# Edge features of a graph kernel's first message stage computed one stage earlier, with gathers that add to the row buffers

### What does this kernel compute?

```python
def _L1_gnn_ref(node_features, edge_index, edge_features, msg_W1, msg_b1, msg_W2, msg_b2, ...):
    src, dst = edge_index[0], edge_index[1]
    h_src = node_features[src]
    h_dst = node_features[dst]
    msg_in = jnp.concatenate([h_src, h_dst, edge_features], axis=-1)
    h = jax.nn.silu(msg_in @ msg_W1 + msg_b1)
    messages = h @ msg_W2 + msg_b2
    aggregated = jax.ops.segment_sum(messages, dst, num_segments=node_features.shape[0])
    ...
```

### Which lines change?

In `send` the records are transposed in pairs of tiles, a column of ones is put in by the scale and bias of ScalarE's copy, TensorE multiplies each tile by the 50 edge rows of `msg_W1` and the bias, ScalarE copies the result (128x1024 a group) out of PSUM and issues its store to a new DRAM array `feats`. To free PSUM, the banks `psK` and `psX` become single, and of the marks' 1,568 columns the last 32 are summed after the loop. In `edge1` the record loads, their transposes and the edge-feature matmuls go; SyncE loads `feats` into the row buffers, now eight, and GpSimd's gathers add the source rows to them (`compute_op=ALU.add`).

```diff
 def send_phase(nc, S, a):
     with Phase(nc, "send") as ph:
-        DEEP, G, MQ = 8, 4, 4
-        MW = TE // MQ
+        DEEP, G, MQ, MW, NM, KM = 8, 4, 3, 512, NT // 16, 8
+        MAIN = MQ * MW
+        REST = TE - MAIN
+        H, NE, EP, NF = 2 * D, 50, 64, 4
...
-        hotc = ph.sbs("hotc", 2, [P, TE], BF16)
+        hotc = ph.sbs("hotc", 2, [P, MAIN], BF16)
+        restp = ph.sbs("restp", 2, [P, KM, P], BF16)
+        restc = ph.sbs("restc", 2, [P, KM, REST], BF16)
...
-        psK = [ph.bank(f"psK{k}") for k in range(2)]
-        psX = [ph.bank(f"psX{k}") for k in range(2)]
+        we = ph.sb("we", [P, H])
+        half = ph.sb("half", [P, 2])
+        own = ph.sb("own", [P, 2])
+        eT = ph.sbs("eT", 2, [P, 2, P])
+        fe = ph.sbs("fe", NF, [P, 2, 2, H])
+        psK, psX, psE = (ph.bank(n) for n in ("psK", "psX", "psE"))
+        psF = ph.ctx.enter_context(nc.psum_tensor("send_psF", [P, 2, 2 * H], F32))
...
+                wait(sp, s_T[b], r)
                 wait(sp, s_sent[b], r * 16 * G)
                 sp.dma_start(pl[b][:], rec[:, bass.ds(g * G, G), :]).then_inc(s_rec[b], 16)
...
+            for i in range(NM // KM):
+                wait(v, s_used, i - 1)
+                m = slice(i * KM, (i + 1) * KM)
+                v.tensor_tensor(restp[i % 2][:], S.iota[:].rearrange("p (k n) -> p k n", k=1).to_broadcast([P, KM, P]),
+                                over(S.mark_p[:, m], KM, P), ALU.is_equal)
+                v.tensor_tensor(restc[i % 2][:], col[:, MAIN:].rearrange("p (k n) -> p k n", k=1).to_broadcast([P, KM, REST]),
+                                over(S.mark_c[:, m], KM, REST), ALU.is_equal).then_inc(s_restv, 1)
...
         @block.scalar
         def _(act):
-            def step(s, g, b, r):
-                act.wait_ge(s_X[b], r + 1)
-                wait(act, s_sent[b], r * 16 * G)
-                act.activation(row[b][:], psX[b % 2][:, :].rearrange("p (k d) -> p k d", k=G),
-                               ACT.Copy).then_inc(s_row[b], 1)
-            runs(GT, [0], DEEP, act, step)
+            act.wait_ge(s_own, 4)
+
+            def step(s, g, b, r):
+                if s == 0:
+                    act.wait_ge(s_F[b], r + 1)
+                    wait(act, s_kept[b % NF], (r * (DEEP // NF) + b // NF) * 16)
+                    act.activation(fe[b % NF][:], psF[:, :, :].rearrange("p k (q c) -> p q k c", q=2),
+                                   ACT.Copy).then_inc(s_f[b], 1)
+                elif s == 1:
+                    act.wait_ge(s_X[b], r + 1)
+                    wait(act, s_sent[b], r * 16 * G)
+                    act.activation(row[b][:], psX[:, :].rearrange("p (k d) -> p k d", k=G),
+                                   ACT.Copy).then_inc(s_row[b], 1)
+                elif s == 2:
+                    act.wait_ge(s_f[b], r + 1)
+                    act.dma_start(S.feats[bass.ds(g * 2, 2), :, :].rearrange("g p c -> p g c"),
+                                  fe[b % NF][:].rearrange("p q k c -> p q (k c)")).then_inc(s_kept[b % NF], 16)
+                else:
+                    o, n = two_before(b, r, DEEP)
+                    act.wait_ge(s_T[b], r + 1)
+                    wait(act, s_F[o], n)
+                    act.activation(eT[b % 2][:].rearrange("p q e -> p (q e)"), psE[:, 0:2 * P], ACT.Identity,
+                                   scale=own[:, 0:1], bias=own[:, 1:2]).then_inc(s_eT[b], 1)
+            runs(GT, [1, 1, 1, 0], DEEP, act, step)
...
-                o, n = two_before(b, r, DEEP)
+                o, n = before(b, r, 1, DEEP)
                 if s == 0:
                     pe.wait_ge(s_key[b], r + 1)
                     wait(pe, s_ohT[o], n)
                     for k in range(G):
-                        last = pe.matmul(psK[b % 2][:, k * P:(k + 1) * P], key[b][:, k:k + 1].to_broadcast([P, P]),
+                        last = pe.matmul(psK[:, k * P:(k + 1) * P], key[b][:, k:k + 1].to_broadcast([P, P]),
                                          S.ident_b[:], start=True, stop=True)
                     last.then_inc(s_K[b], 1)
-                elif s == 2:
+                elif s == 1:
+                    pe.wait_ge(s_eT[b], r + 1)
+                    wait(pe, s_f[o], n)
+                    for q in range(2):
+                        for k in range(2):
+                            c = slice(EP * k, EP * (k + 1))
+                            last = pe.matmul(psF[:, k, q * H:(q + 1) * H], eT[b % 2][c, q, :], we[c, :], start=True, stop=True)
+                    last.then_inc(s_F[b], 1)
+                elif s == 4:
+                    pe.wait_ge(s_rec[b], (r + 1) * 16)
+                    wait(pe, s_eT[o], n)
+                    for q in range(2):
+                        last = pe.transpose(psE[:, q * P:(q + 1) * P],
+                                            pl[b][:].rearrange("p k c -> p (k c)")[:, 2 * q * PC:2 * q * PC + P], S.ident[:])
+                    last.then_inc(s_T[b], 1)
+                elif s == 3:
...
-                        last = pe.matmul(psX[b % 2][:, k * P:(k + 1) * P], ohT[b % 2][:, k, :],
+                        last = pe.matmul(psX[:, k * P:(k + 1) * P], ohT[b % 2][:, k, :],
...
-            runs(GT, [7, 8, 8], DEEP, pe, step)
+            runs(GT, [7, 8, 8, 8, 7], DEEP, pe, step)
...
+            for i in range(NM // KM):
+                pe.wait_ge(s_restv, i + 1)
+                for k in range(KM):
+                    last = pe.matmul(psK[:, 0:REST], restp[i % 2][:, k, :], restc[i % 2][:, k, :], start=(i == 0 and k == 0),
+                                     stop=(i == NM // KM - 1 and k == KM - 1))
+                last.then_inc(s_used, 1)
...
 def edge1_phase(nc, S, a, agg):
     with Phase(nc, "edge1") as ph:
         H = 2 * D
-        NE, EP = 50, 64
         DEEP, LAG = 8, 4
-        pl = ph.sbs("pl", NB, [P, G2, EP])
         ix = ph.sbs("ix", DEEP, [P, G2], I32)
-        fs = ph.sbs("fs", NB, [P, G2, H])
+        fs = ph.sbs("fs", DEEP, [P, G2, H])
         fd = ph.sbs("fd", 2, [P, G2, H])
         oh = ph.sbs("oh", NB, [P, G2, P])
         ohb = ph.sbs("ohb", 2, [P, G2, P], BF16)
         ohT = ph.sbs("ohT", 2, [P, G2 * P])
-        eT = ph.sbs("eT", 2, [P, P])
         h = ph.sbs("h", 2, [P, G2, H])
-        we = ph.sb("we", [P, G2, H])
...
         @block.sync
         def _(sp):
-            sp.wait_ge(s_zero, 2 + 2 * NB)
-            for k in range(G2):
-                sp.dma_start(we[EP * k:EP * k + NE, k, :], a.L1_gnn_msg_W1[2 * D:2 * D + NE, :]).then_inc(s_w, 16)
-                sp.dma_start(we[EP * k + NE:EP * k + NE + 1, k, :], a.L1_gnn_msg_b1.rearrange("(a d) -> a d", a=1)).then_inc(s_w, 16)
-
-            def step(s, g, b, r):
-                o, n = before(b, r, NB, DEEP)
-                wait(sp, s_T[o], n)
-                sp.dma_start(pl[b % NB][:, :, 0:NE], rec[:, bass.ds(g * G2, G2), 0:NE]).then_inc(s_rec[b], 16)
+            def step(s, g, b, r):
+                wait(sp, s_h[b], r)
+                sp.dma_start(fs[b][:].rearrange("p k c -> p (k c)"),
+                             S.feats[bass.ds(g, 1), :, :].rearrange("a p c -> p (a c)")).then_inc(s_ff[b], 16)
+
+            def step2(s, g, b, r):
                 o, n = two_before(b, r, DEEP)
                 wait(sp, s_H[o], n)
                 for k in range(G2):
                     at = sp.value_load(S.blk[0:1, bass.ds(g * G2 + k, 1)], min_val=0, max_val=NBLK - 1)
                     sp.dma_start(fd[b % 2][:, k, :], S.tab_b[bass.ds(at * P, P), :]).then_inc(s_fd[b], 16)
-            runs(GT, [0], DEEP, sp, step)
+            runs(GT, [0, 4], DEEP, sp, lambda s, g, b, r: (step if s == 0 else step2)(s, g, b, r))
 
         @block.gpsimd
         def _(pool):
-            runs(GT, [0], DEEP, pool,
-                 lambda s, g, b, r: gather_on(pool, b, ix, fs, S.tab_a, s_ix, s_got, s_turn, r))
+            def step(s, g, b, r):
+                pool.wait_ge(s_ff[b], (r + 1) * 16)
+                pool.wait_ge(s_ix[b], r + 1)
+                pool.sem_inc(s_turn, 1)
+                for k in range(G2):
+                    pool.indirect_dma_start(fs[b][:, k, :], None, S.tab_a[:],
+                                            bass.IndirectOffsetOnAxis(ap=ix[b][:, k:k + 1], axis=0),
+                                            compute_op=ALU.add).then_inc(s_got[b], 16)
+            runs(GT, [0], DEEP, pool, step)
...
-                    rows = fs[b % NB][:]
+                    rows = fs[b][:]
                     v.tensor_tensor(rows, psH[b % 2][:, :, 0:H], rows, ALU.add).then_inc(s_in[b], 1)
...
-                    wait(act, s_h[p], q)
+                    wait(act, s_got[b], r * 16 * G2)
                     act.activation(ix[b][:], S.e_src[:, bass.ds(g * G2, G2)], ACT.Copy).then_inc(s_ix[b], 1)
...
-                    act.activation(ohT[b % 2][:], psT[b % 2][:, 0:G2 * P], ACT.Copy)
-                    act.activation(eT[b % 2][:], psT[b % 2][:].bitcast(F32)[:, P:2 * P], ACT.Copy).then_inc(s_TT[b], 1)
```

(76 more changed lines are left out.)

### Where does the old version spend its time?

The page is one execution under the profiler, slowest core; times in us unless marked ns, Lnnn a source line. Parts: engine busy times, 40 slices in busy tenths (PEclk is TensorE's granted clock), DMA queues, the critical chain, the costliest instruction groups (busy, mean ns, idle before and its releaser), DMA issues. The chain is left out here.

```text
span 13222.5 us, 229631 instructions
## 1 busy us (share of the span) xinstructions
PE 9062.6 (69%) x51429; PEld 6811.3 (52%) x51626; DVE 7779.7 (59%) x18397; ACT 4272.6 (32%) x14053; POOL 8516.9 (64%) x9167
## 2 busy tenths in 40 slices
PE   8666666555555589799999998777777775444444
PEld 7555555444344478655555555545545474333333
DVE  9877777444334467566565554477777734333334
ACT  0322222111111156455555554455555432000002
POOL 0677777777777744566666663377777704777775
PEclk9877777655555599899999999999899966555555
DMA  5333333222222289566666665222222311222224
GB/s 198 47 50 49 49 49 49 59 75 74 74 74 73 69 277 321 165 186 185 184 185 184 184 184 128 51 56 56 56 56 56 54 24 54 52 52 52 52 52 58
DMA packets 2004069, 1307.26 MB, mean 99 GB/s; under 512 B 1477267, under 2 KB 1755599, under 8 KB 2003970
## 3 DMA queue, kind: packets, MB, share of 16 engines
q1 hardware_dynamic: 1679682, 604.85, 19.7%
q0 software_dynamic: 324288, 701.18, 19.0%
HBM read 939.12 MB, written 372.83 MB: 99 GB/s over the span
## 5 line engine op out<-in xcount | busy, mean ns | idle before, releaser
L1114 POOL DMA_INDIRECT edge_fs<-tab_a,edge_ix x1664 | 1615.8, 971 | 1076.7 <-ACT edge_ix L1235 564.0
L2090 POOL DMA_INDIRECT edge_ys<-tab,edge_ix x1664 | 1583.2, 951 | 905.6 <-issue 507.0
L461 POOL DMA_INDIRECT records<-place_pl,place_place x1568 | 1609.1, 1026 | 838.1 <-issue 477.2
L638 POOL DMA_INDIRECT by_src<-send_row,send_pl x1664 | 1683.8, 1012 | 516.2 <-issue 507.1
L1636 POOL DMA_INDIRECT edge_sv<-tab,edge_ix x1664 | 1613.2, 969 | 550.4 <-issue 420.8
L2134 PE MATMUL edge_psA<-edge_ys,edge_oh 128*128 128x128 f32 x3328 | 861.4, 440 | 1262.6 <-DMA edge_ys<-tab,edge_ix 1245.0
L2134 PEld LDWEIGHTS edge_psA<-edge_ys,edge_oh 128*128 128x128 f32 x3328 | 741.1, 328 | 1383.0 <-issue 1199.9
L1751 PE MATMUL edge_psA<-edge_oh,edge_m 128*128 128x128 f32 x6656 | 952.0, 302 | 566.1 <-DVE edge_m L1732 565.6
L1751 PEld LDWEIGHTS edge_psA<-edge_oh,edge_m 128*128 128x128 f32 x6656 | 868.7, 211 | 635.0 <-DVE agg L1691 613.1
L1262 PE MATMUL edge_psH<-edge_fd,edge_ohT 128*128 128x256 f32 x3328 | 923.6, 400 | 191.4 <-issue 108.5
L731 PE MATMUL send_psX<-x_res,send_ohT 128*128 x3328 | 802.5, 417 | 294.8 <-DVE send_ohT L675 176.2
(11 more groups left out here) (356 smaller groups left out, 22374.7 us busy)
## 6 DMA issues: line engine op xcount, KB each, us to landing
edge_fd<-tab_b SPq DMA_DIRECT2D x1664, 128.0 KB
max_row<-by_src SPq DMA_DIRECT2D x392, 256.0 KB, 4.2
running<-max_back POOLq DMA_DIRECT2D x392, 256.0 KB
records<-count_tmpl SPq DMA_DIRECT2D x64, 858.0 KB, 20.2
send_pl<-records SPq DMA_DIRECT2D x416, 132.0 KB, 2.4
edge_pl<-records SPq DMA_DIRECT2D x832, 50.0 KB
place_pl<-in_edge_attr SPq DMA_DIRECT2D x390, 100.0 KB
by_src<-send_row,send_pl POOLq DMA_INDIRECT x1664, 2.3
```

The source lines that it names most:

```text
L461: pool.indirect_dma_start(S.records[:], bass.IndirectOffsetOnAxis(ap=place[b][:, k:k + 1], axis=0), pl[b][:, k, :], None, bounds_check=bou ...
L638: pool.indirect_dma_start(S.by_src[:], bass.IndirectOffsetOnAxis(ap=at, axis=0), row[b][:, k, :], None, bounds_check=bound, oob_is_err=Fal ...
L1114: pool.indirect_dma_start(rows[b % len(rows)][:, k, :], None, table[:], bass.IndirectOffsetOnAxis(ap=ix[b][:, k:k + 1], axis=0)).then_inc( ...
L2090: pool.indirect_dma_start(ys[b][:, k, :], None, table, bass.IndirectOffsetOnAxis(ap=ix[b][:, k:k + 1], axis=0)).then_inc(s_got[b], 16)
```

### What were the times without the change?

| | before |
|---|---|
| time, median of 3 runs | 13217.96 us (13217.54 to 13225.31) |
| profiled execution, its own time | 13224.11 us |
| span of the profiled execution | 13222.5 us |
| mean granted TensorE clock | 0.787 of full speed |
| busy over the span | PE 69%, PEld 52%, DVE 59%, ACT 32%, POOL 64% |
| DMA | 1307.26 MB, mean 99 GB/s |
| send, first scatter to last | 2471.5 to 4661.4 us |
| edge1, first destination-row matmul to last | 5547.8 to 8169.5 us |

### What did the forecast say?

The prediction took edge1 as bound by TensorE, with GpSimd next and transfers close behind, and send as bound by GpSimd. 13218 us less 290 us for edge1 plus 80 us for send gave about 13010 us, range 12800 to 13520.

### Did it help?

The edit cost 3.4% of the run time.

| | before | after |
|---|---|---|
| time, median (runs) | 13217.75 us (4) | 13672.34 us (4), 13661.27 to 13676.21 |
| ratio to before | | 1.0344, 95% interval 1.033 to 1.0359 |
| span of the profiled execution | 13222.5 us | 13659.7 us |
| first to last scatter of send | 2189.9 us | 2173.5 us |
| first to last destination-row matmul of edge1 | 2621.7 us | 3097.4 us |

The kernel became 3.4% slower, and all of it is in edge1: the span grew by 437 us, and of this edge1 took 476 us more, while what comes ahead of edge1's first matmul became 29 us shorter (5519.0 against 5547.8 us) and what comes behind its last one became 10 us shorter.

The account below looks back on a forecast made before the run.

Parts of the forecast that it names:

- The next limit is GpSimd: a gather is 0.971 us: Edge1: after TensorE's relief, GpSimd limits next, at 0.971 us a gather plus 0.31 us issue, 2.56 us a group.
- The way to the other side: Edge1: adding gathers also read their destination, transfers 3.1 to 3.8 us a group, kernel near 13550 us; slower 0.42.
- TensorE's relief: Edge1: 581 us of edge-feature matmuls and 231 us of record transposes leave TensorE, 1.94 us a group remaining.
- The 290 us for edge1: Edge1: a group falls to 2.8 us, 832 x 0.35 us, about 290 us less.
- 80 us: Send: single banks and the marks' remainder behind the loop cost 60 us for the loop and 20 us for its tail.
- The step that a busier TensorE would be granted more clock: Send: TensorE's 3.5 us a group at full clock fits; at clock 0.56 it would be 6.3 us and not fit.

### Why was the prediction wrong?

The change computes the edge features in the scatter stage (send), where TensorE had room, and lets GpSimd's gathers in the message stage (edge1) add the source rows to them. 13010 us was forecast, in a range of 12800 to 13520; 13672 us was measured, 3.4% more than before.

**The main cause is the adding gather.** Its GpSimd instruction takes 1.55 us where the plain one takes 0.97 us, with 0.31 us of issue behind each in both; two a group make 3.72 us, and that is edge1's pace, where TensorE had set 3.15 us. 0.57 us times 832 groups is 474 us, and edge1 grew by 476 us. With the add alone put into the kernel before, it took 13704 us against 13194 us. With the add alone taken out of the changed kernel, it took 13281 us against 13672 us.

**"The next limit is GpSimd: a gather is 0.971 us" is the step that failed.** It named the right engine and gave it the duration of a plain gather. The change also gave that instruction a new operand, and the term that was mis-sized is its duration: 0.971 us was put down, 1.551 us was measured, so 2.56 us a group became 3.72 us. The prediction did say that no row of before shows an adding gather, but it drew from this only a cost in the transfers; on GpSimd the price was carried over as it stood.

**The way to the other side had nearly the right time for the wrong reason.** It said that the adding gather must read its destination too, that the transfers would become 3.1 to 3.8 us a group, and that the kernel would end near 13550 us, 122 us below what was measured. The transfers did become heavy: 0.96 busy after, 3.57 us of a group's 3.72. But they do not set the pace. With the adding gathers kept and the load of the feature rows taken out they were 0.77 busy and the kernel took 13663 us; with adding gathers of half the bytes they were 0.79 busy and it took 13659 us; the instruction stayed at 1.54 to 1.55 us in both. A unit at 0.96 beside one that has no gap is not yet the limit.

**TensorE's relief came, smaller than forecast, and it does not show.** Forecast was 1.94 us of TensorE a group at full clock, from 2.92 us. With the add taken out it was busy 1651 us in 745 groups, 2.22 us at a granted clock of 0.97. The forecast took the rows of two matmul groups (581 and 231 us) off the engine's busy time of 2413 us. But the matmul groups' rows of that stretch add up to 2813 us, since they overlap, and the three groups that stay are 915, 851 and 236 us of them, 2.42 us a group of two tiles. So less than the two rows could come free. This term did not set the time.

**The 290 us for edge1 fails without the add as well.** The forecast had GpSimd at 2.56 us and transfers at 2.35 to 2.9 us as the only limits behind TensorE. With plain gathers the pace was 3.22 us, no better than before. The forecast left out SyncE, which issues three loads a group and needs 2.88 us for that, and the two destination-row buffers, whose reload waits for the matmuls of two groups ago. With plain gathers and four such buffers the pace was 3.00 us and the kernel took 13079 us; with plain gathers, two buffers and no load of the feature rows it was 2.80 us and 12937 us. The kernel before was already close to this limit: from one pair of destination-row loads to the next SyncE took 2.92 us at the least and 3.06 us in the median, beside a pace of 3.15 us. Shares of busy time do not show this, because a queue that only issues is not counted as busy.

**Send cost nothing, where 80 us had been put down.** The step that a busier TensorE would be granted more clock held: 0.56 before, 0.82 after, with 1486 us busy of 2100 instead of 1116. ScalarE rose to 0.42 busy, and the scatter stayed at 1.00 us and 0.30 us of issue. First to last scatter was 2174 us, against 2190 us.

The Trainium skill, in DMA: Bandwidth & Descriptors, section "SWDGE vs HWDGE vs iDMA", says that a GpSimd core runs software which computes the descriptors of the transfers it issues. No trace here shows that software at work; what fits with it is that the instruction's time did not follow the bytes (1.54 us for rows of 512 bytes, 1.55 us for rows of 1,024). Why the add needs 0.58 us more is not shown by a run.

The Trainium skill, in Collectives: The Full Stack, section "The bandwidth ceiling: the fold count and why AG ≠ RS ≠ AR", says of a ReduceScatter between cores that its add needs two source reads, and that this halves the throughput. The local gather here agrees with that in size: an adding one took 14.4 us of one transfer engine's time, a plain one of as many bytes 7.2 us. This cost was not what set the time.

### What carries over to other kernels?

An instruction that gets a new operand gets a new price: where it sits on the engine that will be the next limit, one short run with only that operand changed, in the old kernel, can settle the change before the rest is built (here it took 13704 us against 13194 us). Before work is taken off the limiting engine, list every in-order stream that runs beside it, the issuing queues with the intervals between their instructions too, and every pair of buffers with the loop that reloads it: their cycles, which the busy shares do not show, can be the next limits. When two units look full, take load off one of them only and see whether the pace moves.

### What did the runs show of the hardware?

- The adding indirect gather of 128 rows took 1.54 to 1.56 us on GpSimd, in the rows of four kernels, with 1,024-byte and 512-byte rows, beside transfers of 0.77 and of 0.96; the plain one took 0.96 to 0.97 us.
- An adding gather moves its rows in more packets and takes twice the transfer engines' time for the same bytes. The queue of the gathers (packets, MB, share of 16 engines) in 5600 to 8000 us, first in the kernel before (1,539 gathers), then in the kernel after (1,294):

```profile
q0 software_dynamic: 73792, 201.62, 28.7%
```

```profile
q0 software_dynamic: 186193, 169.56, 48.4%
```

  That is 48 packets a gather and 7.2 us of one engine's time before (0.287 x 2400 us x 16 / 1539), and 144 packets and 14.4 us after. With half the bytes it was again 144 packets, and 8.7 us.
- In SyncE's queue a load shows as 0.33 us, and two loads whose addresses are read at run time as 1.50 us from the start of the first to the end of the second. With one other load between the pairs, the interval from pair to pair was 2.86 us at the shortest and 2.88 us in the median of 771 (plain gathers, four destination-row buffers). So for 1.9 us of it (2.88 less three times 0.33) the queue showed neither a load nor, in nearly all groups, a wait for an engine. Without the other load the shortest interval was 2.35 us.
